# Relation layer of a graph network: gathered tiles taken in pairs with one first node, spans of 13 nodes, and VectorE's steps in another order

## The edit

- Gathered tiles are taken in pairs that share their first node, and a pair may span 13 nodes where a tile could span 8. PE sums both tiles of a pair into one result (the second matmul accumulates), DVE adds five results a step instead of ten, each of 8 x 13 elements instead of 8 x 8, and `table` holds one first node per pair.
- The units are four and six tiles instead of five and five. The gathered rows have room for 30 tiles instead of 35, and the matrices start where the room ends.
- The check of the input compares the first nodes of successive pairs too.
- DVE's marking and scaling are functions of their own with a semaphore each. The wide product is made tile by tile, so PE's wide sum waits for its own tile's product. DVE's order is new: other work stands between two instructions of which the second waits for the first; the seven comparisons are spread over the step; the register loads stand behind the wide product instead of at the end of the step.

```diff
-SPAN = 8
+PAIR = 2
+SPAN = 13
 STEP_TILES = 10
-UNIT_TILES = 5
-PARTS_OF_STEP = [(0, UNIT_TILES), (UNIT_TILES, STEP_TILES)]
-HELD_UNITS = 7
+PARTS_OF_STEP = [(0, 4), (4, STEP_TILES)]
+HELD_STEPS = 3
+HELD_UNITS = 2 * HELD_STEPS
 RECENT_UNITS = 4
-HELD = HELD_UNITS * UNIT_TILES
+HELD = HELD_STEPS * STEP_TILES
 BASIS = BASES * SPAN
...
-    return STEP_TILES * step + PARTS_OF_STEP[i][1] + wraps_to(step - 1, "gathered")
+    return (STEP_TILES * step + PARTS_OF_STEP[i][1]) // PAIR + wraps_to(step - 1, "gathered")
...
-                n, i = 2 * step + j // UNIT_TILES, j % UNIT_TILES
-                if i == 0 and n >= RECENT_UNITS:
+                i = 0 if j < PARTS_OF_STEP[0][1] else 1
+                n = 2 * step + i
+                if j == PARTS_OF_STEP[i][0] and n >= RECENT_UNITS:
                     half = n - RECENT_UNITS
                     pool.wait_ge(s_u, UNIT[half // 2, "tile", half % 2] + 1)
-                pool.indirect_dma_start(G[:, n % HELD_UNITS * UNIT_TILES + i, :], None, x1_d,
+                pool.indirect_dma_start(G[:, step % HELD_STEPS * STEP_TILES + j, :], None, x1_d,
...
-                for j in range(end - first):
-                    last = nc.tensor.matmul(bank(UNIT_BANKS[n % RING_BANKS], BASIS, j * BASIS), G[:, half % HELD_UNITS * UNIT_TILES + j, :],
-                                            C[s % 2][:, first + j, :, :].rearrange("p b j -> p (b j)"), start=True, stop=True)
+                for j in range(first, end):
+                    last = nc.tensor.matmul(bank(UNIT_BANKS[n % RING_BANKS], BASIS, (j - first) // PAIR * BASIS), G[:, s % HELD_STEPS * STEP_TILES + j, :],
+                                            C[s % 2][:, j, :, :].rearrange("p b j -> p (b j)"), start=(j % PAIR == 0), stop=(j % PAIR == PAIR - 1))
...
-                pe.wait_ge(s_c2, i + 1)
+                pe.wait_ge(s_c2, PER * i + c + 1)
...
-            def matrix(s):
+            def places_marked(s):
                 if s:
                     dve.wait_ge(s_c, 2 * s)
-                link(nc.vector.tensor_tensor(PLACE, numbers(STEP_TILES, SPAN), spread(of_step(LOC, s), STEP_TILES, SPAN), ALU.is_equal))
+                nc.vector.tensor_tensor(PLACE, numbers(STEP_TILES, SPAN), spread(of_step(LOC, s), STEP_TILES, SPAN), ALU.is_equal).then_inc(s_marked, 1)
+
+            def places_scaled(s):
+                dve.wait_ge(s_marked, s + 1)
                 nc.vector.tensor_tensor(PLACE, PLACE, spread(of_step(NORM, s), STEP_TILES, SPAN), ALU.mult).then_inc(s_place, 1)
-                dve.wait_ge(s_place, s + 1)
-                dve.wait_ge(s_coefc, s + 1)
+
...
+            def wide_matrix(i, c):
+                if c == 0:
+                    dve.wait_ge(s_place2, i + 1)
+                    if i >= 2:
+                        dve.wait_ge(s_u, UNIT[i - 2, "wide", PER - 1] + 1)
+                    dve.wait_ge(s_coefc, i + 1)
+                coef = COEF[i % 2][:, (STEP_TILES + c) * BASES:(STEP_TILES + c + 1) * BASES]
+                nc.vector.tensor_tensor(C2[i % 2][:, c, :, :], coef.unsqueeze(2).to_broadcast([P, BASES, WIDE]),
+                                        PLACE2[:, c, :].unsqueeze(1).to_broadcast([P, BASES, WIDE]), ALU.mult).then_inc(s_c2, 1)
+
...
                 if s < STEPS:
                     for j, base in enumerate(first):
                         tile_added(s, 0, j, base)
-                if s + 1 < STEPS:
-                    matrix(s + 1)
+                        if j == 0 and further:
+                            places_marked(s + 1)
+                        if j == 1 and further:
+                            places_scaled(s + 1)
+                if grouped:
+                    wide_marked(s + 1)
+                if further:
+                    matrix(s + 1, 0)
+                if grouped:
+                    wide_scaled(s + 1)
+                if further:
+                    matrix(s + 1, 1)
                 for m in range(len(OUT_ORDER)):
                     if OUT_AT[m] == s - 1:
                         summed(m)
                 if s < GROUPS:
                     wide_added(s, 0, wide[0])
+                if marking:
+                    sources(s + 3, 0)
+                if s < GROUPS:
                     wide_added(s, 1, wide[1])
-                if s + 3 < GROUPS:
-                    sources(s + 3)
-                if s + 1 < GROUPS:
-                    wide_matrix(s + 1)
+                for c in range(PER):
+                    if marking:
+                        sources(s + 3, c + 1)
+                    if grouped:
+                        wide_matrix(s + 1, c)
+                wide_now, last = wide, rest
+                if further:
+                    first, wide, rest = tile_heads(s + 1, 0), wide_heads(s + 1), tile_heads(s + 1, 1)
                 for n in events_in(s - 1):
                     if consumed(n) == "joined":
                         joined(n)
@@ -1865,16 +1917,20 @@
                     freed = events_to(s - 1, reused)
                     if freed:
                         dve.wait_ge(s_freed, freed)
-                    if s < GROUPS:
-                        wide_added(s, 2, wide[2])
-                        wide_added(s, 3, wide[3])
-                    for j, base in enumerate(rest):
+                if s < GROUPS:
+                    wide_added(s, 2, wide_now[2])
+                if marking:
+                    sources(s + 3, 5)
+                if s < GROUPS:
+                    wide_added(s, 3, wide_now[3])
+                if s < STEPS:
+                    for j, base in enumerate(last):
                         tile_added(s, 1, j, base)
+                        if j == 0 and marking:
+                            sources(s + 3, 6)
                 for n in events_in(s):
                     if wraps(n):
                         wrapped(n)
-                if s + 1 < STEPS:
-                    first, wide, rest = tile_heads(s + 1, 0), wide_heads(s + 1), tile_heads(s + 1, 1)
```

More of the change, by code:

```diff
@@ L1470, in violations @@
                 link(nc.vector.tensor_tensor(JUNK[:, TBLK:2 * TBLK], NATD[:, :, HALF_TILE - 1], NATD[:, :, 0], ALU.subtract))
-                link(nc.vector.tensor_scalar(JUNK[:, 0:2 * TBLK], JUNK[:, 0:2 * TBLK], float(SPAN), None, ALU.is_ge))
+                pairs = (WHOLE - REGION) // PAIR
+                heads = HEADS[:, REGION:REGION + PAIR * (pairs + 1)].rearrange("p (n two) -> p n two", two=PAIR)[:, :, 0]
+                beside = JUNK[:, 2 * TBLK:2 * TBLK + pairs]
+                link(nc.vector.tensor_tensor(beside, heads[:, 1:pairs + 1], heads[:, 0:pairs], ALU.subtract))
+                link(nc.vector.tensor_scalar(JUNK[:, 0:2 * TBLK + pairs], JUNK[:, 0:2 * TBLK + pairs], float(SPAN), None, ALU.is_ge))
                 link(nc.vector.scalar_tensor_tensor(JUNK[:, 0:TBLK], NATD[:, :, P - 1], float(N), JUNK[:, 0:TBLK], ALU.is_lt, ALU.mult))
-                link(nc.vector.tensor_reduce(bad[:, 2:3], JUNK[:, 0:2 * TBLK], AX, ALU.add))
+                link(nc.vector.tensor_reduce(bad[:, 2:3], JUNK[:, 0:2 * TBLK + pairs], AX, ALU.add))
                 for col, later, first, end, extra in ((3, LATEST, FIRST_G, NBLK - 1, 0), (4, EARLIEST, FIRST_G, NBLK - RING_BLOCKS, (RING_BLOCKS - 1) * P - SPAN)):
@@ L1530, in _ @@
             offsets_found(1)
-            link(nc.vector.tensor_copy(table[:], HEADS[0:1, 0:TILES]))
+            link(nc.vector.tensor_copy(table[:], HEADS[0:1, REGION:TILES].rearrange("p (n two) -> p n two", two=PAIR)[:, :, 0]))
             link(nc.vector.tensor_scalar(table[:], table[:], RING_NODES - 1, None, ALU.bitwise_and))
@@ L1750, in sources, with matrix @@
-            def sources(i):
-                dve.wait_ge(s_srow[i % 2], 16 * (i // 2 + 1))
-                if i >= 2:
-                    dve.wait_ge(s_gs, i - 1)
-                for k in range(CLASS_BLOCKS):
-                    last = nc.vector.tensor_scalar(ST2[i % 2][:, k, :], SROW[i % 2], NODE[:, k:k + 1], None, ALU.is_equal)
-                last.then_inc(s_st2, 1)
+            def matrix(s, i):
+                if i == 0:
+                    dve.wait_ge(s_place, s + 1)
+                    dve.wait_ge(s_coefc, s + 1)
+                    if s >= 2:
+                        dve.wait_ge(s_u, UNIT[s - 2, "tile", 1] + 1)
+                first, end = PARTS_OF_STEP[i]
+                ks, n = slice(first, end), end - first
+                coef = COEF[s % 2][:, 0:STEP_TILES * BASES].rearrange("p (t b) -> p t b", b=BASES)
+                nc.vector.tensor_tensor(C[s % 2][:, ks, :, :], coef[:, ks, :].unsqueeze(3).to_broadcast([P, n, BASES, SPAN]),
+                                        PLACE[:, ks, :].unsqueeze(2).to_broadcast([P, n, BASES, SPAN]), ALU.mult).then_inc(s_c, 1)
@@ L1758, in heads_loaded, with sources @@
+            def sources(i, k):
+                if k == 0:
+                    dve.wait_ge(s_srow[i % 2], 16 * (i // 2 + 1))
+                    if i >= 2:
+                        dve.wait_ge(s_gs, i - 1)
```

(25 more changed lines are left out.)

44 lines of the change are left out of this document (20 added, 24 removed).

## What the kernel has to compute

```python
hsrc = h[src]                      # 200000 x 128
coef = w_comp[etype]               # 200000 x 8, one row per relation (32)
for b in range(8):
    msg = msg + hsrc @ weight[b] * coef[:, b][:, None]
msg = msg * norm
node_repr = segment_sum(msg, dst, num_segments=6250) + bias_param
x = layernorm(x + relu(node_repr))
```

## The kernel as it stood

| | us |
|---|---|
| median of 3 runs | 3788.11 |
| lowest, highest | 3780.69, 3792.09 |
| profiled execution, its own time | 3789.68 |
| its span, first to last instruction | 3787.9 |
| busy in the span: PE | 3315.4 (88%) |
| DVE | 2466.3 (65%) |
| POOL | 2442.2 (64%) |
| ACT | 1361.5 (36%) |

### One profiled run, no edit

One profiled execution on the slowest core, in us unless ns is written; L12 is line 12 of the kernel. 1 busy time (PEld: TensorE's weight loads), 2 busy tenths in 40 slices (PEclk: granted clock), 3 DMA queues, 4 the chain that ended last, 5 costly groups with the idle time before them and its releaser, 6 DMA issues.

```text
span 3787.9 us, 52562 instructions
## 1 busy us (share of the span) xinstructions
PE 3315.4 (88%) x16935; PEld 2226.6 (59%) x17077; DVE 2466.3 (65%) x4684; ACT 1361.5 (36%) x3452; POOL 2442.2 (64%) x2636
## 2 busy tenths in 40 slices
PE   3999999998999898999999788878888889798886
PEld 3889999995543333543344455556555666565564
DVE  7999999996686565101203476667666676666675
ACT  5999999992000000000101332223222322232221
POOL 5888888881016666445541477767776767676774
PEclk6999999999999999999999899999999989899997
DMA  6677677778879999999999323323322323232322
GB/s 180 192 206 206 204 209 207 208 205 278 269 230 250 248 236 257 268 266 261 275 266 302 92 74 73 76 68 76 75 76 66 77 70 78 69 73 68 79 66 52
DMA packets 532789, 618.45 MB, mean 163 GB/s; under 512 B 74011, under 2 KB 460127, under 8 KB 532399
## 3 DMA queue, kind: packets, MB, share of 16 engines
q1 hardware_dynamic: 478895, 528.52, 49.6%
q0 software_dynamic: 53616, 86.51, 9.4%
HBM read 445.83 MB, written 168.99 MB: 162 GB/s over the span
## 4 chain that ended last, share of the span: by engine, by line
PE 33%; DVE 21%; ACT 18%; DMA 11%; issue 9%; DVEq 7%; POOL 1%; SPq 0%; POOLq 0%; ACTq 0%
PE PS L1230 19%; ACT arena L844 11%; DMA arena<-adjacency 10%; ACT arena L860 6%; DVE XT L1775 5%; DVEq L1759 5%; DVE H L1755 5%; PE PS L1282 3%; PE PS L1325 2%; DVE arena L1784 2%; PE PS L1308 2%; PE PS L1344 2%; PE PS L1118 2%; DVEq L1775 1%; DVE arena L1734 1%
## 5 line engine op out<-in xcount | busy, mean ns | idle before, releaser
L796 POOL DMA_INDIRECT arena<-x_table,rec x1140 | 1185.1, 1040 | 458.2 <-issue 329.7
L775 POOL DMA_INDIRECT sorted_records<-arena x428 | 505.8, 1182 | 603.3 <-PE PS L1230 516.6
L1118 PE MATMUL PS<-arena 128*98 128x128 f32 x6272 | 761.6, 279 | 46.6 <-DVE arena L1514 13.0
L1118 PEld LDWEIGHTS PS<-arena 128*98 128x98 f32 x6272 | 708.1, 166 | 96.5 <-issue 50.8
L732 POOL TENSOR_SCALAR arena<-iota,H,arena 128x98 f32<-128x98 f32 x980 | 675.4, 705 | 91.0 <-PE PS L1118 88.3
L1230 PE MATMUL PS<-arena,X 128*128 128x512 f32 (+1 forms) x1274 | 545.0, 577 | 59.6 <-DMA arena<-adjacency 59.4
L844 ACT ACTIVATE arena<-arena 128x98 f32<-128x98 f32 x1568 | 583.2, 687 | 12.7 <-DVE arena L1512 12.6
L1230 PE MATMUL PS<-arena,H 128*128 128x512 f32 (+1 forms) x1274 | 535.5, 575 | 31.2 <-DMA arena<-adjacency 30.9
L860 ACT ACTIVATE arena<-PS 98x1024 f32<-98x1024 f32 x392 | 520.2, 1327 | 12.3 <-PE PS L1118 12.3
L1775 DVE TENSOR_TENSOR XT<-XT,PS 128x64 f32 x1140 | 252.0, 221 | 407.8 <-issue 137.0
L1282 PE MATMUL PS<-H,X 128*128 128x512 bf16 x1447 | 461.6, 395 | 62.4 <-DVE H L1755 52.6
(11 more groups left out here) (259 smaller groups left out, 2901.7 us busy)
## 6 DMA issues: line engine op xcount, KB each, us to landing
arena<-adjacency SPq DMA_DIRECT2D x294, 768.0 KB, 8.4
adjacency<-arena SPq DMA_DIRECT2D x196, 784.0 KB
arena<-adjacency SPq DMA_DIRECT2D x98, 832.0 KB, 6.5
arena<-x_table,rec POOLq DMA_INDIRECT x1140
XT<-sorted_source_rows SPq DMA_DIRECT2D x112, 128.0 KB
arena<-in_edge_type SPq DMA_DIRECT2D x226, 48.0 KB
arena<-in_edge_type SPq DMA_DIRECT2D x226, 32.0 KB
XT<-sorted_relations SPq DMA_DIRECT2D x448, 8.0 KB
```

Source lines behind the costliest of these rows:

```text
L775: pool.indirect_dma_start(rec2_d, bass.IndirectOffsetOnAxis(ap=SLOT[:, t:t + 1], axis=0), R4[:, t, :], None).then_inc(s_scat, 16)
L796: pool.indirect_dma_start(G[:, n % HELD_UNITS * UNIT_TILES + i, :], None, x1_d, bass.IndirectOffsetOnAxis(ap=SRC[:, t:t + 1], axis=0)).the ...
L1118: last = nc.tensor.matmul(bank(2 * q + j // 4, P, j % 4 * P)[0:M1, :], S1[:, r, :], S2[:, r, :], start=True, stop=True)
```

## Expected

DVE was taken to lead the relation layer, POOL close behind; afterwards POOL would set it. 2127 + 1476 (114 steps of 12.95) + 6 + 34 = 3643 us span, 3645 with 1.8 added; range 3600 to 3715.

## Measured

The edit saved 3.4% of the run time.

| | before | after |
|---|---|---|
| median on one chip, 4 runs each (us) | 3784.40 | 3655.52 |
| lowest, highest | 3779.67, 3792.09 | 3647.55, 3662.47 |
| profiled execution, its time | 3789.68 | 3649.32 |
| its span | 3787.9 | 3647.5 |

The ratio is 0.9657 (95% interval 0.9625 to 0.9689): faster by 3.4%. The forecast was 3645 (3600 to 3715).

A forecast was written before the change was run, and what follows sets the result against it.

The forecast's parts named there:

- What bounded before: Relation layer, 14.2 us a step: DVE leads at 13.20 us a plain step, POOL catches up and waits 106 us.
- What bounds after: Relation layer: POOL sets the stage at 12.95 us a step, with DVE at 11.4 and PE at most 12.1.
- Holds: 0.62 us a step: POOL's gathers held by DVE instructions with two SBUF inputs: 0.62 us a step, between 0 and 1.1.
- The formula: Expected hold of gathers per step, random starts: (DVE instruction length - 0.13)² / 2 / gather spacing; 0.77 us for the old wide product.
- DVE 11.4 us a step: DVE's pace in the relation layer after the change: 10.4 us summed by parts plus 1 us, against 13.2 before.
- register loads, 1.3 exposed: Three loads behind the last wide product: 1.3 us a step not hidden, within 1.0 to 2.7.
- 1 us for what heavy steps add: Allowance in DVE's step on top of the 10.4 us sum, giving 11.4; heavy steps also normalize an output chunk.
- DVE and PE still set the step: Rival, chance 0.15: loads cost 2.7 us and PE's waits partly stay; step 13.4 us, time 3695 us.
- PE's columns at nothing: PE's gathered matmuls: 104 columns instead of 64 cost no time; at most 1.6 us a step if by columns.
- Gaps of POOL: 0.289: Idle before each POOL gather that waits for nothing: 289 ns, from 329.7 us over 1140 gathers.
- The sum: Whole kernel: start 2127, stage 1476, POOL waits 6 and tail 34 make a span of 3643 us.
- The slower rival: Rival, chance 0.05: seventh comparison, behind a wait for PE's sum, idles PE each step; 3819 us at 14.5 a step.

The follow-up runs named there:

- product-by-tile run: Kernel before with only the wide product split into four instructions of 336 elements, one behind the other; ratio 1.006.
- fillers with one input: Changed kernel plus one or three unused DVE reductions of 1024 elements a step, one SBUF input each; ratio 0.965 with one, 0.969 with three.
- run with PSUM places: Changed kernel with scaled places written to PSUM and five result banks instead of six, so no product has two SBUF inputs; ratio 0.949.
- three fillers: Changed kernel plus three unused DVE reductions of 1024 elements a step, one SBUF input each; ratio 0.969.
- the filler: Changed kernel plus one unused DVE product of 1008 elements a step, both inputs in SBUF; ratio 0.979.

## Review

### Why the prediction was right, step by step

- *What bounded before: DVE, with POOL close behind.* Right, shown by the product-by-tile run in the old order (88 us less on POOL, time up), and by either of the order and the pairs alone taking all waits away. The gap of 2.2 us that the prediction puts down to the loads is seen in the trace only; no run takes them alone out of the kernel before.
- *What bounds after: POOL.* Right: its waits are gone, PE waits for gathers, the fillers with one input are free.
- *Holds: 0.62 us a step.* Right in size, 0.064 x 10 = 0.64 (1008 - 944 ns), in the tally 34.3 us by the wide product and 28.0 by the others, where I had 26 (0.23 a step) and 30 (0.26). The formula takes starts at random, and they are not: in the kernel before the long product held 100.9 us, where it gives 86, and moving the loads alone shifts all holds by 10 us. So that the sum comes within 0.02 us a step is partly luck. The comparisons, for which I allowed up to 0.15 a step (17 us), cost 5.6 by themselves and up to 5.3 more by the gathers that they hand on to the wide product. The Trainium skill ("SBUF — State Buffer", § Who interferes with whom) says that a VectorE instruction with at most one SBUF input, outside two-port modes, doesn't contend: the run with PSUM places agrees, products 0, and so does the one-input filler. The comparisons read one tensor and do hold, by up to 0.13 us; whether they run in the two-port mode of which the prediction speaks, no run showed. The same section infers that `tensor_tensor` doesn't stall descriptor generation; here a gather's instruction on POOL did stall, by up to 1.25 us before (2197 - 944), and which of POOL's reads is held no run showed.
- *DVE 11.4 us a step: mis-sized.* The idle time of 4.2 in 13.1 leaves 8.9 (9.0 in the window of 2200 to 3600 us). The term that failed is "register loads, 1.3 exposed": they run while products and comparisons that are already issued keep DVE busy, and none is exposed. Of the rest, 0.6 is in "1 us for what heavy steps add", which measured 0.4, and 0.5 in additions and places, 2.0 by the sum and 1.5 measured: most gaps of chained pairs that I had taken are gone in the new order. It cost the forecast nothing, since DVE stayed under POOL, but it set my expectation of the three fillers wrong by some 4% of the time, and it made "DVE and PE still set the step" (0.15) look nearer than it was.
- *PE's columns at nothing.* Right: 0.123 us a record, and from one record's start to the next 112 ns in the median both with 64 columns before and with 104 after.
- *Gaps of POOL: 0.289.* Off by 0.016: I divided the 329.7 us of gaps by all 1140 gathers, but they stood before 1082 of them; the gap is 0.305 each, and there is one before those that waited too (0.27 us from the end of PE's sum in each of the 23 waits over 0.5 us). That is 18 us more, and of the 106 us that I took for waits 89 were.
- *The sum.* Predicted: 2127 + 1476 + 6 + 34 = 3643. Measured: 2120.0 + 1495.9 + 0 + 31.6 = 3647.5. The 18 us of gaps and 2 of holds were offset by 6 of waits, 2.4 of tail, and 7 in the start. That they cancel to 4.5 us is luck. The 7 us of the start can't be put down to the change: on the other chips it lies anywhere between 2069 and 2087, with nearly the same code ahead of it in all versions.
- *The slower rival* (seventh comparison behind PE's sum) didn't come, as DVE is ahead; with three fillers on DVE its wait appears (149.5 us in 70), and the time still goes up by 0.3% only.
- *What I did not see*: that the pairs bring nothing beside the new order, and cost 0.6%, most of it through their longer products. My own formula for the hold had it (0.26 us a step for these two products, 2 x (0.49 - 0.13)² / 2 / 1.29 = 0.10 for two of 320 elements), had I asked it for the parts apart.

### What to carry to other kernels

When two engines are close under the same pace, cost each edit against both: what shortens the one may lengthen what the other is held by, and each alone may show nothing. Where POOL issues indirect DMAs all the time, look at the maximum of their duration, not only the mean: if it is far above the median, find the VectorE instructions with two SBUF inputs, and move one input to PSUM. Splitting them helps too, but less: in the changed kernel the four short products still held 34 us, and with an input in PSUM nothing. A register load costs only what the engine's queue doesn't cover: here 1.8 us a step, none of it exposed.

### What the runs showed of the hardware

- A gather that starts in a VectorE product with both inputs in SBUF ends 0.82 us after it. The first 0.02 us are an exception: six gathers started there in the long product of the kernel before, and each took its 0.94. With one input in PSUM a gather takes its 0.94 us wherever in the product it starts, and the product of 624 elements 0.80, with both in SBUF 0.81.
- A hold can be carried over several instructions: 1.65 us over a comparison, a product and the filler.
- A sum over 1024 elements with one SBUF input holds nothing (mean 1007 ns with it and 1008 without).
- Comparisons (f16 in, bf16 out) hold a gather rarely and by some 0.1 us, 5.6 us in all for 784 of them, but a gather held by one can be handed on to the product behind it (ten gathers, 5.3 us).
- The gap between two gathers is 0.305 us in every version where POOL doesn't wait; where it does, the gather starts 0.27 us after the end of PE's sum.
- Behind 5.67 us without work, PE ran at a granted clock of 0.50 (1.2 GHz), and twelve records of 104 columns took 2.86 us instead of 1.48. The record, and the stretch in the columns of the earlier trace rows:

```profile
3620.34 2.86 PE L1313 MATMUL PS<-arena 128*128 128x104 f32 x12 [5.67 <-DMA arena<-x_table,rec]
```

```profile
3620.00:3623.00 3.00, 2.66 (x13) 2.69 (x14) 0.00 (x0) 0.00 (x0) 0.00 (x0) 0.50 0.00 0
```
